# Tile 0 of an attention and feed-forward layer: input in five pieces, identity products before the data, a new order of rotary work and down weights

## The diff under test

It acts on tile 0 alone. The two half loads of x become five pieces with a semaphore each (chunks 0, 1, 2 to 3, 4 to 5, 6 to 7), each ahead of its own value weights; later tiles keep the halves, and their counts drop by one. TensorE does 28 products of the identity with itself into bank 3, after the constants have landed and ahead of the first values; the first value product of that bank overwrites them. ScalarE copies one column of the constants ahead of its first eviction. VectorE does the rotary cosine product of group 1 and 2 ahead of the sine step (product and sum) of group 0, and that of group 3 ahead of the sine step of group 1. The last four of the 24 down weight loads are issued after the gate and up weights of chunks 16 and 17, where they were issued ahead of that of chunk 15.

```diff
+X0_PART = [(0, 1), (1, 2), (2, 4), (4, 6), (6, 8)]
...
+        names += [f"x0_{a}" for a, b in X0_PART]
...
-                        e.wait_ge(G["x16a"], 16 * t)
-                        e.wait_ge(G["x16b"], 16 * t)
+                        e.wait_ge(G["x16a"], 16 * (t - 1))
+                        e.wait_ge(G["x16b"], 16 * (t - 1))
...
-                    if dc == 0:
-                        e.wait_ge(G["x16a"], 16)
-                    elif dc == 4:
-                        e.wait_ge(G["x16b"], 16)
+                    if dc in (0, 1, 2, 4, 6):
+                        e.wait_ge(G[f"x0_{dc}"], 16)
                     e.wait_ge(wv_ld[dc], 16)
...
             e.wait_ge(G["const"], 16 * 4)
+
+            for k in range(28):
+                e.matmul(out=bank(3)[:, 0:128], lhsT=id16[:], rhs=id16[:], start=True, stop=True)
 
             first_values()
...
             e.wait_ge(G["const"], 16 * 4)
+
+            e.copy(out=rs2[:, 0:1], in_=consts[:, 0:1])
             e.wait_ge(G["ones"], 1)
...
-            for j in range(2):
-                rope_cos(0, j)
-                rope_sin(0, j)
+            rope_cos(0, 0)
+            rope_cos(0, 1)
             rope_cos(0, 2)
+            rope_sin(0, 0)
             rope_cos(0, 3)
+            rope_sin(0, 1)
...
-            for k in range(2):
-                x16_load(0, k)
-                for dc in range(4 * k, 4 * k + 4):
+            for a, b in X0_PART:
+                e.dma_start(out=x16.ap().rearrange("p (c n) -> p c n", c=DC)[:, a:b, :],
+                            in_=x_fm[0, 128 * a:128 * b, 0:TILE].rearrange(
+                                "(c p) n -> p c n", p=128)).then_inc(G[f"x0_{a}"], 16)
+                for dc in range(a, b):
                     wv_load(dc)
...
             for hc in range(HC):
 
-                if hc < 12:
+                if hc < 10:
                     wd_load(2 * hc)
                     wd_load(2 * hc + 1)
                 if 3 <= hc < 6:
                     gu_load(9 + hc)
                 elif 12 <= hc < HC - 3:
                     gu_load(hc + 3)
+                if 13 <= hc < 15:
+
+                    wd_load(2 * hc - 6)
+                    wd_load(2 * hc - 5)
```

## The computation

```python
qkv = x @ W_qkv                                  # 1024 -> 3 * 1024
q, k, v = jnp.split(qkv, 3, axis=-1)             # then heads, windows of 128
bk, bv = look_around(k), look_around(v)          # own window and the one before
bq = bq * cos(q_freqs) + rotate_half(bq) * sin(q_freqs)
bk = bk * cos(freqs) + rotate_half(bk) * sin(freqs)
sim = where(mask, mask_value, einsum('bhwid,bhwjd->bhwij', bq, bk))
out = einsum('bhwij,bhwjd->bhwid', softmax(sim), bv)
x = layernorm(x + out @ W_out)
h = silu(x @ (w_gate / 127).T) * (x @ (w_up / 127).T)
return layernorm(x + h @ (w_down / 127).T)
```

## The kernel as it stood

| | |
|---|---|
| median of three runs | 1581.49 us (1580.32 to 1583.49) |
| profiled execution | 1579.64 us |
| span of the slowest core | 1577.9 us (cores from 1571.8) |
| TensorE busy | 1537.5 us, 97% of the span |
| VectorE, ScalarE, GpSimd busy | 39%, 31%, 14% |
| chain that ended last | TensorE 92%, DMA 4%, VectorE 2%, issue 1%, ScalarE 1% |
| DMA, mean over the span | 127 GB/s moved, HBM read 316.81 MB |

### Profiler output for the unedited kernel

How to read it: one execution, slowest core, us unless ns; L and a number is a source line. 1 busy time by engine, 2 the same in 40 slices (tenths; PEclk the granted TensorE clock), 3 DMA queues, 4 the chain that set the end, 5 groups by cost and what they waited for, 6 DMA issues and landing times.

```text
span 1577.9 us, 24287 instructions; the slowest of 8 cores (1571.8 to 1577.9 us)
## 1 busy us (share of the span) xinstructions
PE 1537.5 (97%) x9032; PEld 732.0 (46%) x9032; DVE 622.7 (39%) x1037; ACT 483.4 (31%) x700; POOL 215.1 (14%) x398
## 2 busy tenths in 40 slices
PE   6899999999999999999999999999999999999998
PEld 2444445444454444544445444554445444455443
DVE  0763136433373224622246222562326523264113
ACT  1542233322343223332233322433224322333110
POOL 7002110111101211011110111101110011110000
PEclk9999999999999999999999999999999999999999
DMA  9999993598925988269882798737986399727551
GB/s 153 203 198 150 149 137 84 85 172 150 152 58 103 175 151 134 60 125 172 141 130 69 126 173 141 121 75 129 173 133 107 74 154 167 128 60 134 83 92 54
DMA packets 103538, 200.17 MB, mean 127 GB/s; under 512 B 33664, under 2 KB 41984, under 8 KB 103424
## 3 DMA queue, kind: packets, MB, share of 16 engines
q0 software_dynamic: 62624, 157.31, 65.2%
q1 hardware_dynamic: 40800, 41.31, 8.5%
HBM read 316.81 MB, written 16.78 MB: 211 GB/s over the span
## 4 chain that ended last, share of the span: by engine, by line
PE 92%; DMA 4%; DVE 2%; issue 1%; ACT 1%; SPq 0%; DVEq 0%; POOL 0%; ACTq 0%; POOLq 0%
PE sc L493 40%; PE dn L403 21%; PE dn L450 6%; PE pvb L316 5%; PE dn L316 5%; PE dn L323 3%; PE pvb L323 2%; PE sc L364 2%; DMA gu<-wgu_d 2%; PE pvb L383 2%; PE sc L316 2%; PE pvb L428 1%; DMA wv<-wv_d 1%; PE sc L323 1%; PE sc L338 0%
## 5 line engine op out<-in xcount | busy, mean ns | idle before, releaser
L493 PE MATMUL sc<-y_fm,gu 128*128 128x512 bf16 (+2 forms) x2800 | 618.0, 377 | 5.0 <-DMA gu<-wgu_d 4.3
L493 PEld LDWEIGHTS sc<-y_fm,gu 128*128 128x128 bf16 x2800 | 272.0, 98 | 332.4 <-issue 10.1
L841 DVE TENSOR_TENSOR h_sb<-pt,sc 128x512 bf16<-128x512 bf16 x191 | 131.3, 688 | 641.7 <-PE sc L493 591.8
L403 PE MATMUL dn<-wd,h_sb 128*128 128x512 bf16 x1536 | 346.4, 379 | 0.0
L663 ACT ACTIVATE pt<-sc,consts 128x512 bf16<-128x512 f32 x191 | 131.2, 688 | 327.6 <-PE sc L493 327.5
L403 PEld LDWEIGHTS dn<-wd,h_sb 128*128 128x128 bf16 x1536 | 144.1, 98 | 167.6
L628 ACT ACTIVATE pt<-sc,consts 128x1024 f16<-128x1024 f32 x112 | 129.7, 1201 | 217.1 <-PE sc L364 217.0
L980 POOL DMA_DIRECT2D gu<-wgu_d x174 | 92.0, 529 | 672.2 <-PE sc L493 631.9
L450 PE MATMUL dn<-wo,attn_fm 128*128 128x512 f16 x512 | 115.7, 379 | 0.8 <-DVE r L801 0.4
L822 DVE SCALAR_TENSOR_TENSOR r<-dn,consts,y_tm 128x512 f32<-128x512 f32 x64 | 48.1, 751 | 125.6 <-PE dn L403 125.6
L967 POOL DMA_DIRECT2D qk<-wqk_d x96 | 53.4, 562 | 258.8 <-PE sc L316 179.2
(11 more groups left out here) (151 smaller groups left out, 1135.2 us busy)
## 6 DMA issues: line engine op xcount, KB each, us to landing
gu<-wgu_d POOLq DMA_DIRECT2D x174, 512.0 KB, 7.5
qk<-wqk_d POOLq DMA_DIRECT2D x96, 256.0 KB, 8.0
out_tm<-r SPq DMA_DIRECT2D x32, 512.0 KB, 2.7
rotb<-qraw SPq DMA_DIRECT2D x224, 64.0 KB, 6.0
xt<-x_tm POOLq DMA_DIRECT2D x30, 256.0 KB, 7.5
x<-x_fm POOLq DMA_DIRECT2D x14, 512.0 KB, 13.2
wd<-wgu_d POOLq DMA_DIRECT2D x12, 512.0 KB, 70.1
wd<-wd_d POOLq DMA_DIRECT2D x24, 256.0 KB, 10.6
```

What stands on the lines that cost most here:

```text
L403: mm = e.matmul(out=bank(D_BANK[p]), lhsT=h_sb[:, hc * TILE + w * 128:hc * TILE + (w + 1) * 128], rhs=wd[:, hc * 1024 + half * 512:hc * 10 ...
L493: mm = e.matmul(out=bank(b0 + part)[:, w0 * 128:w1 * 128], lhsT=wt[:, part * 1024 + dc * 128:part * 1024 + (dc + 1) * 128], rhs=y_fm[:, dc ...
L841: e.tensor_tensor(out=h_sb[:, hc * TILE:(hc + 1) * TILE], in0=a_sb[hc % 2], in1=bank(gu_bank(t, hc) + 1), op=ALU.mult).then_inc(G["h"], 1)
```

## Expected

The prediction took TensorE, busy 97% of the span, to bound the kernel. Gains of 1.5 (start), 0.7 (vhat wait) and 1.3 (weight wait) summed to 3.5 us, giving 1578.0 us, range 1575.0 to 1581.5.

## On the chip

Change in run time: +0.29%.

The kernel with the change took 1585.83 us (median of seven runs), the kernel before 1581.38 us beside it: ratio 1.0029, 95% interval 1.002 to 1.0039. It is slower by 4.45 us, where 1578.0 us was forecast.

What follows compares the result with a forecast made beforehand.

Steps and rivals of the forecast that it cites:

- The wait should go, with the later loads about 2 us ahead of need by my estimate.: Gate and up part of tile 0: a 1.33 us weight wait goes, gaining 1.3 us; later loads about 2 us early.
- case for the other side: Tile 0: later down weights and starved start make loads 2 to 3 us late, 1586 us; chance of slower 0.06.
- Their bytes do not change: Start of tile 0: the loads carry the same bytes, so the last value weight lands at about 27.3 us.
- term of minus 1.5 us: Start of tile 0: first values end near 29.1 us against about 30.7, a gain of 1.5 us.
- The identity products take the slow stretch.: Start of tile 0: identity products run during TensorE's lower clock, which cost the first matmuls about 2.5 us.
- The ScalarE copy takes away the 0.70 us that TensorE waits for vhat.: First eviction of tile 0: an early copy moves a one-time start cost out, gaining 0.7 us.
- The rotary order is worth about nothing.: Rotary work of tile 0: reordering products and sums gains about nothing, since ten query and key products hide it.

## Afterwards

### Why the prediction was wrong

The main cause of the loss is the later down weight loads: moved alone, they made the kernel 4.1 us slower (1582.9 against 1578.7 us), and with everything but them the loss fell from 4.4 to 2.1 us. The five pieces of x are the second cause: alone they cost 2.8 us. The two costs do not add up in the time of the slowest core (4.1 and 2.8 against 4.4 us in all). On the mean over the cores of the same executions they are 2.8 and 1.7 us, where the whole change lost 4.9 (1579.8 us against 1574.9 in the profiled execution of the kernel before).

- **"The wait should go, with the later loads about 2 us ahead of need by my estimate."** This is the step that failed. Its first half was right: the 1.33 us that TensorE waited ahead of chunk 15 went. But no row stands behind the 2 us, and the loads came late, not early. The four down weight loads had filled a gap: without them GpSimd issued nothing for 11 us and the DMA share fell to 0.53. Put behind the weights of chunks 16 and 17, they delayed those of chunk 18, which landed 12.35 us after issue, where the window from freed buffer to need is 8.6 to 10.4 us (two chunks, with one or two value products between). On the slowest core with the loads moved alone, TensorE waited 1.29 and 2.94 us for the weights of chunks 17 and 18, and then 16 matmuls took 5.30 us in place of 3.62. The prediction's own case for the other side, new waits behind the later down weights and a starved start, named both causes at 1586 us; a slower kernel was given a chance of 0.06, though no row bounded how late the loads would come.
- **"Their bytes do not change", so the last value weight lands at about 27.3 us.** Wrong too: the same bytes took longer. With the five pieces alone the last one landed at 29.9 us on the mean of the cores, with the whole change at 30.6, in place of 27.4. Three more loads moved the last issue from 6.8 to 8.6 us, and at about the same busy share the DMA engines moved 44 in place of 91 GB/s at 3 to 6 us and 135 in place of 171 at 15 to 21 us, on the mean of the cores. So the term of minus 1.5 us was in truth plus 1.9 at the first score product. Whether the extra issues or the finer mixing of x and weights lowers the rate was not tried.
- **The identity products take the slow stretch.** They did: value products behind them ran at 0.43 us for two from the start or nearly so. But they wait for the last constant and began at 12.2 us on the mean with the whole change, and the first value product came at 15.1 us instead of 13.5. With x in halves they fitted into a wait that was there anyhow, and the gain went into waits for the next weights: the scores started only 0.3 us sooner (48.0 us against 48.3).
- **The ScalarE copy takes away the 0.70 us that TensorE waits for vhat.** Right, as to the wait. Timeline of ScalarE, kernel before, then after:

```profile
29.49 1.28 ACT L670 ACT_TABLE_LOAD   x1 [29.49 <-PE pvb L338]
30.78 1.08 ACT L670 CAST vhat<-pvb 128x512 f16<-128x512 f32 x2
```

```profile
13.65 1.28 ACT L672 ACT_TABLE_LOAD   x1 [13.65 <-DMA idbf<-c_idbf]
14.94 0.19 ACT L672 COPY rs<-consts 128x1 f32<-128x1 f32 x1
```

The table load of 1.28 us now comes while ScalarE has nothing to do, and TensorE no longer waits for vhat. How much of the 0.7 us reached the end is not shown. The Trainium skill, page "ScalarE: Activation LUTs", section "What ACT_TABLE_LOAD costs", gives about 1283 ns for the load; the trace agrees.
- **The rotary order is worth about nothing.** Nothing in the runs speaks against it: TensorE's wait for the rotary work ahead of the scores of tile 0 was 3.2 us in all on the mean core both before and with the whole change. The order was not run by itself.

### What to carry to other kernels

Before a load is moved later in its queue, look at what the queue does in the stretch that it leaves and in the one that it enters: here the loads that filled a forced gap held up little, and behind a ring of three buffers the slack was less than the delay that they brought. Splitting a load so that its first part lands sooner can make the last part land later, and where all of it is needed before the next stage, only the last part counts. Warming an engine up while it waits gains only what the wait for its next input doesn't take back.

### What the runs showed of the hardware

- Neighbouring cores lose unequally. In the kernel with the later down weights alone, and in the one with the whole change, the core of each pair (0 and 1, 2 and 3, and so on) that came to the gate products later always had the longer stretch to the down products: 109.9 against 106.2 us on the mean with the later down weights alone. The Trainium skill, page "HBM Reference", section "Specifications (TRN2)", says that the two cores of a pair share the bandwidth of their HBM. This fits, but no run had one core of a pair alone.
- In the stretches from 15 us on that are shown here with full DMA engines, 161 to 177 GB/s were written, but for the start with the pieces (131). The weights lose half their bytes in the cast (in the kernel before, the load queue wrote 157 MB in all, and 317 MB were read from HBM), so about 322 to 354 GB/s were read. The Trainium skill, page "DMA: Bandwidth & Descriptors", section "Specifications", gives a limit of about 358 GB/s of HBM per core; the trace agrees.
- A wait for weights can cost TensorE more than its length. With the down weights moved alone, a wait of 2.94 us was followed by matmuls at the lower level of the clock (1.2 GHz, about 0.43 us each; the granted clock over the next 3.4 us was 0.55): about half of the next 16 went so, 1.7 us in all. After a wait of 2.29 us on another core the 16 took 3.61 us as usual. In the gate and up part of this kernel and of the whole change, all seven waits of 2.72 us or more were followed by the lower clock and none of up to 2.47 us; among the value products at the start it came after waits of 2.02 and 2.31 us and not after one of 2.61. So the length of the wait alone does not decide it.
- The identity products may cost clock; this is not shown. In 26 of 37 executions of the kernels that have them (of the separate kernels), some cores had a mean granted clock of about 0.98 or less, against 17 of 72 of the kernels without, run beside them; of the whole change's own seven executions it was one. In a profile of the change without the later down weights, cores 6 and 7 were granted 0.81 at 30 to 60 and at 120 to 180 us and 1.00 behind 240 us, and they took 1598.5 and 1596.4 us, against 1572.3 to 1577.7 on the other six, which kept their clock. With most of these executions counted in, the kernels with the products are slower than the kernel before by 0.5 to 1.1% (intervals between 1.0016 and 1.0170), so the medians above speak for cores that kept their clock.
